# The output stage's three projections in 64x64 tiles of TensorE, its stores in four pieces, its loop written out

**Profile.** One profiled execution on the slowest core, in us unless ns is written; L12 is line 12 of the kernel. 1 busy time (PEld: TensorE's weight loads), 2 busy tenths in 40 slices (PEclk: granted clock), 3 DMA queues, 4 the chain that ended last, 5 costly groups with the idle time before them and its releaser, 6 DMA issues.

```text
span 970.1 us, 23034 instructions
## 1 busy us (share of the span) xinstructions
PE 861.7 (89%) x9481; PEld 601.2 (62%) x9481; DVE 671.1 (69%) x1019; ACT 485.7 (50%) x618; POOL 198.2 (20%) x155
## 2 busy tenths in 40 slices
PE   5997567999988999899987788999999996999997
PEld 3665234445444454444445568999999993777775
DVE  4888676588769686877877642555566655777776
ACT  3675777876665655565643123222222213565554
POOL 2001000222212222222242000000000005666660
PEclk9998669999988999899999889999999997999999
DMA  9824002233333333211121111333333310111111
GB/s 191 178 38 49 6 11 82 106 130 128 108 122 129 125 107 137 91 25 25 27 48 24 24 66 47 117 130 129 103 128 130 130 66 1 47 61 54 54 63 67
DMA packets 48313, 80.08 MB, mean 83 GB/s; under 512 B 15328, under 2 KB 24672, under 8 KB 47200
## 3 DMA queue, kind: packets, MB, share of 16 engines
q1 hardware_dynamic: 43104, 69.86, 23.6%
q10 hardware_dynamic: 5120, 8.92, 3.7%
HBM read 59.90 MB, written 35.19 MB: 98 GB/s over the span
## 4 chain that ended last, share of the span: by engine, by line
PE 75%; DVE 11%; ACT 7%; issue 4%; POOL 1%; DMA 1%; ACTq 1%; SPq 0%; DVEq 0%; POOLq 0%
PE ps L1259 71%; PE ps L1641 2%; PE ps L1633 1%; ACT XB L621 1%; DVE st L968 1%; ACT WK L614 1%; PE ps L1362 1%; DVE RG L1117 1%; DVE WK L957 1%; ACT WK L627 1%; ACT WK L558 1%; DVE WK L888 1%; ACT RG L627 1%; ACT WK L581 1%; ACT WK L588 1%
## 5 line engine op out<-in xcount | busy, mean ns | idle before, releaser
L1259 PE MATMUL ps<-WK,RG 128*128 128x256 f32 (+2 forms) x1280 | 242.8, 387 | 10.2 <-DVE WK L888 5.0
L1259 PEld LDWEIGHTS ps<-WK,RG 128*128 128x128 f32 (+1 forms) x1280 | 226.7, 265 | 25.5 <-DVE WK L888 9.8
L1259 PE MATMUL ps<-WK,WT 64*64 64x512 f32 (+2 forms) x1216 | 188.2, 633 | 16.1 <-DVE WK L1033 6.8
L627 ACT ACTIVATE WK<-ps,BC 128x1024 f32<-128x1024 f32 x96 | 105.8, 1115 | 95.8 <-PE ps L1259 82.3
L1259 PE MATMUL ps<-RG,WT 64*64 64x512 f32 (+1 forms) x832 | 143.2, 650 | 8.8 <-DVE RG L1011 5.0
L739 ACT ACTIVATE WK<-ps 128x1024 f32<-128x1024 f32 x48 | 49.2, 1024 | 164.5 <-PE ps L1259 164.5
L1259 PEld LDWEIGHTS ps<-WK,WT 64*64 64x64 f32 (+1 forms) x1216 | 56.6, 145 | 114.2 <-issue 82.7
L627 ACT ACTIVATE RG<-ps,BC 128x1024 f32<-128x1024 f32 x96 | 105.9, 1116 | 23.9 <-PE ps L1259 23.8
L1259 PEld LDWEIGHTS ps<-WK 32*32 32x32 f32 (+2 forms) x4352 | 72.7, 145 | 50.7 <-issue 40.6
L1259 PE MATMUL ps<-WK 32*32 32x32 f32 (+2 forms) x4352 | 87.0, 236 | 14.1 <-issue 9.7
L536 POOL TENSOR_TENSOR RG<-WK,gates 128x512 f32 (+1 forms) x32 | 42.4, 1325 | 241.9 <-DVE WK L1206 232.9
(11 more groups left out here) (186 smaller groups left out, 1210.7 us busy)
## 6 DMA issues: line engine op xcount, KB each, us to landing
band_rows<-band_tables SPq DMA_DIRECT2D x64, 192.0 KB
band_rows<-band_tables SPq DMA_DIRECT2D x32, 384.0 KB
RG<-band_rows SPq DMA_DIRECT2D x16, 768.0 KB, 4.2
RG<-band_rows SPq DMA_DIRECT2D x8, 1536.0 KB, 6.5
WK<-WK ACTq DMA_DIRECT2D x64, 136.0 KB
XB<-in_x_dram SPq DMA_DIRECT2D x32, 256.0 KB, 12.4
out_dram<-WK SPq DMA_DIRECT2D x64, 128.0 KB, 2.1
band_tables<-sums SPq DMA_DIRECT2D x8, 94.5 KB
```

The source lines that it names most:

```text
L627: nc.scalar.activation(dst, unit(pair(job, s)), ACT.Silu, bias=BC[:, bias:bias + 1]).then_inc(out_of(job, s)[0], 1)
L1259: return nc.tensor.matmul(out, lhsT, rhs, start=start, stop=stop)
```

**Starting point.**

| | before |
|---|---|
| median of 3 runs | 967.46 us |
| lowest, highest run | 960.47, 972.88 us |
| span of the profiled execution | 970.1 us |
| PE busy in the span | 861.7 us (89%) |
| DVE, ACT, POOL busy | 671.1, 485.7, 198.2 us |
| the chain that ended last, by engine | PE 75%, DVE 11%, ACT 7% |
| output stage, first GpSimd instruction to the end | 810.1 to 970.1 us |

**Computes.**

```python
y = einsum('bhwc,cd->bhwd', x, Wf) + bf        # x: group-normed input of the layer
q, ctx, gates = y[..., :C], y[..., C:2*C], y[..., 2*C:]
...                                            # ctx_all: three depthwise convolutions, gated, summed
ctx_all = ctx_all + ctx_global * gates[..., 3:]
modulator = einsum('bhwc,cd->bhwd', ctx_all, Wh) + bh
x_out = q * modulator
x_out = layernorm over c (x_out) * gamma + beta
x_out = einsum('bhwc,cd->bhwd', x_out, Wp) + bp
return x + x_out
```

**Change tried.** The query, the modulator and the last projection no longer use the block-diagonal 128x128 weights. Each becomes matmuls over 64 partitions and 64 output partitions, with one 64x64 copy of the weights: four of 256 columns for q, four for the modulator, sixteen of 128 columns for the projection (before: one of 512, one of 512, four of 256). The output's partitions are then token half and channel instead of image and channel. q and modulator of one image half share a PSUM bank, so that ScalarE takes q after `mod_mm` instead of `q_mm`, and TensorE starts q only after `xo_ready` of the half-slot before, instead of `q_ready`. VectorE's wait for `mod_mm` goes. The stores follow the new layout: four of 64 KB with runs of 512 bytes. `half_slots` loses its hardware loop; all 36 steps are written out.

```diff
-    for n in range(PEELED):
-        step(known(n))
-    with engine.Fori(0, (NHS - PEELED) // 2) as it:
-        for j in range(2):
-            step(looped(it, PEELED + j))
-    for n in range(NHS, NHS + STAGES - 1):
+    for n in range(NHS + STAGES - 1):
         step(known(n))
...
-            return ps[:, 4 + 2 * hh:6 + 2 * hh, :].rearrange("p a n -> p (a n)").rearrange("p (t i m) -> p t i m", t=4, i=2)
+            return ps[:, 4 + 2 * hh:6 + 2 * hh, :].rearrange("p a (j i c) -> p (a j) i c", j=4, i=2)
+
+        def blocks(v):
+
+            return v.rearrange("p (g n) -> p g n", g=BH)
...
-                    for bh in range(BH):
-                        dst = out.rearrange("(g s) h (a q t) c -> g s a h q (t c)", g=BH, a=2, q=W4)
-                        sp.dma_start(dst[bh, bass.ds(s, 1), hh, :, :, :].rearrange("o h q n -> (o h) q n"),
-                                     OT[hh][:, 256 * bh:256 * (bh + 1)]).then_inc(sem(f"stored{hh}"), 16)
+                    dst = out.rearrange("(g s) (k h) (a q t) c -> g k s a h q (t c)", g=BH, k=2, a=2, t=2)
+                    for th in range(2):
+                        for bh in range(BH):
+                            sp.dma_start(dst[bh, th, bass.ds(s, 1), hh, :, :, :].rearrange("o h q n -> (o h) q n"),
+                                         OT[hh][:, 256 * th + P * bh:256 * th + P * (bh + 1)]
+                                         ).then_inc(sem(f"stored{hh}"), 16)
...
-                    act.wait_ge(sem("q_mm"), 2 * s + hh + 1)
+                    act.wait_ge(sem("mod_mm"), 2 * s + hh + 1)
                     if low >= 2:
                         act.wait_ge(sem("xo_ready"), 2 * s + hh - 1)
-                    nc.scalar.activation(QT[hh], ps[:, 1, :], ACT.Identity, bias=BC[:, QB:QB + 1]).then_inc(sem("q_ready"), 1)
+                    nc.scalar.activation(blocks(QT[hh]), ps[:, 1:3, 0:256], ACT.Identity, bias=BC[:, QB:QB + 1]
+                                         ).then_inc(sem("q_ready"), 1)
...
-                    dve.wait_ge(sem("mod_mm"), 2 * s + hh + 1)
                     if low >= 2:
                         dve.wait_ge(sem("xcy_mm"), 2 * s + hh - 1)
-                    STT(out=XO[hh], in0=ps[:, 2, :], scalar=BC[:, HB:HB + 1], in1=QT[hh],
+                    STT(out=blocks(XO[hh]), in0=ps[:, 1:3, 256:512], scalar=BC[:, HB:HB + 1], in1=blocks(QT[hh]),
                         op0=ALU.add, op1=ALU.mult).then_inc(sem("xo_ready"), 1)
...
-                        pe.wait_ge(sem("q_ready"), 2 * s + hh)
-                    mm(ps[:, 1, :], WT[:, WQ, :], G4B[hh]).then_inc(sem("q_mm"), 1)
+                        pe.wait_ge(sem("xo_ready"), 2 * s + hh)
+                    for r, k in ((0, 0), (1, 1), (0, 1), (1, 0)):
+                        p, o = slice(C * r, C * (r + 1)), slice(C * k, C * (k + 1))
+                        last = mm(ps[o, 1 + r, 0:256], WT[p, WQ, p], blocks(G4B[hh])[p, k, :])
+                    last.then_inc(sem("q_mm"), 1)
                     pe.wait_ge(sem("mb_ready"), 2 * s + hh + 1)
-                    if low >= 1:
-                        pe.wait_ge(sem("xo_ready"), 2 * s + hh)
-                    mm(ps[:, 2, :], WT[:, WHI, :], MBT[hh]).then_inc(sem("mod_mm"), 1)
+                    for r, k in ((0, 0), (1, 1), (0, 1), (1, 0)):
+                        p, o = slice(C * r, C * (r + 1)), slice(C * k, C * (k + 1))
+                        last = mm(ps[o, 1 + r, 256:512], WT[p, WHI, p], blocks(MBT[hh])[p, k, :])
+                    last.then_inc(sem("mod_mm"), 1)
...
-                    y = XO[hh].rearrange("p (n t) -> p t n", t=4)
-                    for t in range(4):
-                        last = mm(xcy(hh)[:, t, :, :], y[:, t, :], WT[:, CEN:CEN + 2, :])
+                    y = XO[hh].rearrange("p (g n t) -> p g t n", g=BH, t=2)
+                    for j in range(4):
+                        for k, m in ((0, 0), (1, 1), (0, 1), (1, 0)):
+                            p, o = slice(C * k, C * (k + 1)), slice(C * m, C * (m + 1))
+                            last = mm(xcy(hh)[o, 4 * k + j, :, :], y[p, j // 2, j % 2, o], WT[p, CEN:CEN + 2, p])
                     last.then_inc(sem("xcy_mm"), 1)
```

More of the change, by code:

```diff
@@ L69 @@
 STAGES = 5
-PEELED = 6
 def copies(l, w):
@@ L161, in tick, with half_slots @@
             stage(t - lag)
-def half_slots(engine, step):
+def half_slots(step):
     def known(n):
         return lambda d: ((n - d) // 2, (n - d) % 2, n - d) if 0 <= n - d < NHS else None
-    def looped(it, m):
-        return lambda d: (it + (m - d) // 2, (m - d) % 2, 2)
-    for n in range(PEELED):
-        step(known(n))
-    with engine.Fori(0, (NHS - PEELED) // 2) as it:
-        for j in range(2):
-            step(looped(it, PEELED + j))
-    for n in range(NHS, NHS + STAGES - 1):
+    for n in range(NHS + STAGES - 1):
         step(known(n))
@@ L777, in tail @@
                         act.wait_ge(sem("var_ready"), 2 * s + hh)
-                    nc.scalar.activation(SQT[0].rearrange("p (t m) -> p t m", t=4), xcy(hh)[:, :, 0, :], ACT.Square
+                    nc.scalar.activation(SQT[0].rearrange("p (n c) -> p n c", c=C), xcy(hh)[:, :, 0, :], ACT.Square
                                          ).then_inc(sem("sqt_ready"), 1)
@@ L785, in tail @@
                                          ).then_inc(sem("sd_ready"), 1)
-            half_slots(act, tail)
+            half_slots(tail)
         @block.vector
@@ L1226, in tail @@
                     if low >= 2:
[L1228 to L1232 removed]
+                        dve.wait_ge(sem(f"stored{hh}"), s * (16 * 2 * BH))
+                    ot = OT[hh].rearrange("p (n c) -> p n c", c=C)
+                    r = rs[:, hh, :].rearrange("p (n o) -> p n o", o=1).to_broadcast([P, 8, C])
+                    TT(ot, xcy(hh)[:, :, 1, :], r, ALU.mult).then_inc(sem("scaled"), 1)
                     dve.wait_ge(sem("scaled"), 2 * s + hh + 1)
                     dve.wait_ge(sem("xres_mm"), 2 * s + hh + 1)
[L1235 to L1236 removed]
+                    TT(OT[hh], OT[hh], ps[:, 3, :], ALU.add).then_inc(sem("ot_ready"), 1)
                 if item(0):
@@ L1251, in tail @@
                                             ).then_inc(sem("var_ready"), 1)
-            half_slots(dve, tail)
+            half_slots(tail)
         @block.tensor
@@ L1630, in tail @@
                         pe.wait_ge(sem("ot_ready"), 2 * s + hh)
-                    y = XR[hh].rearrange("p (n t) -> p t n", t=4)
-                    for t in range(4):
-                        last = nc.tensor.transpose(ps[:, 3, P * t:P * (t + 1)], y[:, t, :], ident[:, :])
+                    y = XR[hh].rearrange("p (k n t) -> p k t n", k=2, t=2)
+                    o = ps[:, 3, :].rearrange("p (k g t c) -> p k t g c", k=2, g=BH, t=2)
+                    for k in range(2):
+                        for t in range(2):
+                            last = nc.tensor.transpose(o[:, k, t, :, :], y[:, k, t, :], ident[:, :])
                     last.then_inc(sem("xres_mm"), 1)
```

16 lines of the change are left out of this document (4 added, 12 removed).

**After the run.** Change in run time: -0.77%.

The change makes the kernel 0.8% faster: a median of 960.59 us in 20 runs (954.01 to 969.47) against 967.69 us in 20 runs of the kernel before (960.47 to 976.45). The ratio is 0.9923, 95% interval 0.9898 to 0.9948; it leaves out one slow run of each kernel (969.47 and 976.45). That is within 2%, and with 20 runs of each kernel the interval still stays clear of 1.

What follows compares the result with a forecast made beforehand. A 4.30 us VectorE-ScalarE ring was taken to bound the step once TensorE's 4.59 us shrank. Steps -6.8, begin -1.2, drain -1.0, last stores +1.2 gave -7.8: 967.5 to 959.7 us, range 951 to 969.

Steps and rivals of the forecast that it cites:

- The ring of 4.30 us: Output stage: square root, q, XO, residual sum, tensor_scalar, reduction, next square root; floor of 4.30 us a step without waiting for TensorE.
- The rival that TensorE's time is the bound and comes back in full: Steady steps fall to 3.6 us, saving 25 us there and about 1 elsewhere, some 942 us; chance 0.06.
- TensorE's step: TensorE's work in one output-stage step after the change: 3.2 us, at worst 4.1, both under 4.30.
- The steady steps: Output stage's 25 steps fall from 4.59 to 4.32 us: -6.8 us, bounds -7.3 and -1.5.
- the free 0.26 us: Steady steps: GpSimd's operation may overlap VectorE's tensor_scalar by up to 0.26 us without lengthening it.
- Two bounds of the working: Later TensorE transposes delay GpSimd into the tensor_scalar: half a microsecond later gives 4.53 us a step, 0.7 later 4.62.
- The moved waits in the steady steps: ScalarE's q waiting for the modulator, TensorE's q for XO: both covered, the former by 1.7 us.
- The begin: Start of the output stage: halved first query and modulator at the lower clock bring -1.2 us, bounds 0 and -1.7.
- The drain: End of the output stage: the shorter last projection on the path to the last store brings -1.0 us.
- The last stores: Very end of the stage: two more store issues cost +1.2 us, +0.6 if smaller pieces land sooner.
- The clock: Rival: TensorE, idle about a quarter of each step, loses full clock; some 996 us at half clock throughout; chance 0.08.
- GpSimd lie on the tensor_scalar: Rival in steady steps: collision stretches the tensor_scalar; partly, 964 to 969 us, chance 0.14; fully, some 976 us, slower 0.05.

Runs made afterwards that it cites:

- e2: The changed kernel, four-piece stores included, with the hardware loop kept on ScalarE, VectorE, GpSimd and SyncE; 965.71 us, ratio 0.998 to the kernel before.
- e3: The changed kernel with ScalarE's square root moved behind q of the next step; 941.11 us, ratio 0.9696 to the kernel before.
- e4: The kernel before with ScalarE's square root moved behind q of the next step; 967.45 us, ratio 0.9994.
- e5: The changed kernel with the last projection's sixteen matmuls done twice; 963.45 us, ratio 0.9947 to the kernel before.
- e6: The changed kernel with the last projection's sixteen matmuls done three times; 976.01 us, ratio 1.01 to the kernel before.
- e1: The kernel before with only its output stage's loop written out; 966.55 us, ratio 0.9995.
- e11: The changed kernel with a third buffer for the stored tile and nothing else; 961.18 us, ratio 0.9932 to the kernel before.
- e10: e3 with a third buffer for the stored tile; 931.66 us, ratio 0.9644 to the kernel before.
- e8: e3 with VectorE's tensor_scalar moved behind the reduction; 932.67 us, ratio 0.966 to the kernel before.
- e12: e8 with a third buffer for the stored tile; 928.98 us, ratio 0.9615 to the kernel before.
- e7: The changed kernel with two of the four stores issued by ScalarE's queue from half-slot 29 on; 963.14 us in a single run.

**Why the prediction was right, and where its terms were off.**

**What bounds the stage** was right. The ring of 4.30 us read in the earlier trace rows is the step of the changed kernel to 0.01 us, and e2, e3 and e4 show that it is a loop of its own. The rival that TensorE's time is the bound and comes back in full fails on e2 and e5; the 942 us given for it come about only when the square root leaves the ring as well (941.11, e3). The "Theoretical Speedup" section of the Trainium skill's page "TensorEngine Tiling (Array Packing)", which stood behind that rival, holds for TensorE itself (the query from 0.86 to 0.43 us in e6) and not for the step.

**TensorE's step.** I took 3.2 us; e6 shows 2.97. The projection is 0.89 instead of my 1.1. The 0.3 that I added for changes of tile size had no row behind it; in e6 the modulator takes 0.11 us more than the query, and the transposes 0.12 and 0.09 more than in the kernel before, 0.32 together, but no run shows that changes of tile size are the reason. As predicted, nothing hangs on it: 0.9 us more of it was free.

**The steady steps.** I took -6.8 us (4.59 to 4.32); the 26 steps of the table lost 7.6. Twenty-four of them are at 4.30 to 4.31 and lost 7.0, the first two 0.6. The tensor_scalar takes its bare time:

```profile
L1238 DVE TENSOR_SCALAR RG<-XB,gm x25: 537/541/691, 825.0 to 928.4; 128x512 f32<-128x512 f32 x25
```

GpSimd's L533 stands where it was put, and its collision stays within the free 0.26 us: here it ends at 885.53, 2.38 us after `XO` and 0.15 us into the tensor_scalar. Two bounds of the working don't come out of the terms beside them: with that end at 2.3 and the tensor_scalar at 2.23, transposes half a microsecond later give 4.30 + 0.57 - 0.26 = 4.61, not 4.53, and 0.7 later 4.81, not 4.62. And the lower end of the terms, 957.5, leaves out the last stores; with their +0.6 it is 958.1. The measured steps needed neither bound.

```profile
884.22 1.31 POOL L533 TENSOR_TENSOR RG<-WK,gates 128x512 f32<-128x512 f32 x1
```

**The moved waits in the steady steps** cost nothing, as predicted. VectorE's idle time ahead of `XO` is 22.7 us in 24 times, 0.95 each, still released by ScalarE's q.

**The begin was mis-sized**: predicted -1.2, measured -0.2. The halved query and modulator do bring `XO` of the first half-slot 0.83 us nearer (7.28 us after the first tensor_scalar instead of 8.11). But from the first `XO` to the second it takes 3.66 us instead of 2.58, and by `XO` 2 0.65 us of the gain is lost again. Two things stand there in the trace. The first is the change's wait for `xo_ready` ahead of the query, which I had weighed only in the steady steps:

```profile
810.62 1.13 PE L1254 MATMUL ps<-RG,WT 64*64 64x256 f32 x8 [0.64 <-DVE WK L1216]
```

The second is the clock. It is at half when the stage begins. Before, it is full from 818.47 on, 8.5 us into the stage; TensorE had worked without a gap since 813.46. After, it is full only from 814.71 on, 12.3 us into the stage, with the 0.64 us of idle time in TensorE's work ahead of that. So the second query and modulator, at full clock before, run at half (columns as above, 4.08 us from the second query's start, before and after):

```profile
818.55:822.63 4.08, 4.08 (x18) 2.88 (x17) 3.00 (x4) 2.52 (x4) 3.85 (x4) 1.00 0.00 0
```

```profile
810.62:814.70 4.08, 4.08 (x40) 2.69 (x44) 2.74 (x3) 1.71 (x4) 3.92 (x3) 0.50 0.02 4
```

From start to start they take 0.88 and 1.04 us there, against 0.43 and 0.53 in the next half-slot at full clock. In all ten traced kernels with the tiles the clock is full from 11.7 to 12.8 us into the stage on, in the three without (before, e1, e4) from 8.5 to 8.9. The step that failed is that I put the first query and modulator alone at the lower clock, and no wait ahead of the second. No run took the wait alone away or held the clock, so how the loss is shared between the two stays open.

**The drain was mis-sized**: predicted -1.0, measured +0.35 (from the last `XO` to the last residual sum's end 8.85 us instead of 8.50). The shorter projection did give nearly its microsecond, and a wait for stores took 1.28 us. e11, without that wait, takes 7.61, 0.89 less than before: nearly the term as predicted.

```profile
950.41 0.69 DVE L1228 TENSOR_TENSOR WK<-ps,rs 128x512 f32<-128x512 f32 x1 [1.28 <-DMA out_dram<-WK]
```

The chain of waits there shows why:

```profile
945.89 0.60 SPq L447
946.53 1.70 SPq L447
948.27 2.04 DMA out_dram<-WK
```

The third of the four issues took 1.70 us and so held the fourth back, which lands at 950.32. I had called the stores hidden, from issues of 0.6 us and two steps of 4.3 us. In the drain there is no new `XO` in the way, the residual sums of half-slots 29 and 30 start at 944.59 and 947.21, only 2.62 us apart, and then one slow issue is enough. It is no accident there: in each of the ten traced kernels with four stores one issue of the drain takes 1.12 to 1.92 us, in none of the three with two. Nor is the wait the whole price: e11 takes it away and gains 0.6 us at most, since four issues for each of three half-slots, 2.6 to 2.7 us apart, leave SyncE no time.

**The last stores** were right as a number: +1.2 predicted; from the last residual sum's start to the end 3.9 us before (from 966.27 on) and 5.1 after. In part that is luck: the wait in the drain let SyncE finish the earlier issues, and without it the same stretch takes 5.7 (e11).

**The clock** did not fall in the steady steps: 1.00 in the stretch with PE busy 76%. Nor did GpSimd lie on the tensor_scalar there. Neither of these rivals came.

So the sum of -7.8 us stands against -6.4 in the profiles' stages and -7.1 in the medians. The begin came out 1.0 us worse than predicted and the end, drain and last stores together, 1.2 worse; the steady steps 0.8 better. That 959.7 lies so near to the measured 960.59 is in part luck, errors of opposite sign.

**What to carry to other kernels.**

An engine that is busy 100% can hide a second loop of nearly the same length, none of whose links waits for it. Before costing a faster engine, follow the other engines from start to start through one step: the difference between the two loops is all that the change can bring (here 0.29 of the 1.6 us freed on TensorE). When both loops are found, the second may be opened cheaply: here a square root of 128x8 elements, moved behind the next step's first operation, was worth 0.7 us a step, and only after the first loop was gone. Where two engines hold each other up, a single late operation can turn their order for good (e3 and e10: 6.9 us of steps from one wait of 0.32), so a spare buffer can be worth far more than the waits that it removes. It can also be worth less: in the drain it took away 1.28 us of waiting and gave 0.6 at most, since the issues behind it were the next bound.

**What the runs showed of the hardware.**

A tensor_scalar of 128x512 on VectorE and a tensor_tensor on GpSimd hold each other up, and the one that clearly starts first goes through. In e3's short steps the tensor_scalar starts first (842.92) and keeps its 0.54 us, and GpSimd's operation, begun 0.19 us later, takes 1.55 us instead of 1.31:

```profile
842.92 0.54 DVE L1239 TENSOR_SCALAR RG<-XB,gm 128x512 f32<-128x512 f32 x1
```

```profile
843.11 1.55 POOL L533 TENSOR_TENSOR RG<-WK,gates 128x512 f32<-128x512 f32 x1
```

From 869.27 on GpSimd starts first in every second step, and the tensor_scalar there takes 1.48 us and more. The Trainium skill's page "SBUF — State Buffer", section "Who interferes with whom", says that the two share a pair of ports as an exclusive lock and that the order of issue decides who blocks; both cases agree. A near tie is another matter: by the recorded starts the tensor_scalar is 0.06 us ahead at 821.12 and 851.96 in e8 and at 828.71 in e12, and each time GpSimd's operation goes through and the tensor_scalar ends 0.28 us behind it. A lead of 0.12 us, at 862.57 in e3, was enough.

The stores of 64 KB with runs of 512 bytes now and then take much longer to issue. Of 128 issues by SyncE 11 took over 1.1 us, where none of the 64 issues of 128 KB before took over 0.63. The group of the changed kernel (ns, minimum/median/maximum):

```profile
L447 SPq DMA_DIRECT2D out_dram<-WK x128: 538/598/1914, 820.4 to 953.7; - x128
```

What holds an issue up was not settled. In the changed kernel's steady steps it costs nothing; in its drain a wait of 1.28 us hangs on it; in e7 it held ScalarE's own list for 1.81 us; in e3 it turned the order of two engines.
